# Delta chunk steps: residual sums moved to GpSimd, the second sequence's norm spread over steps two to four

### What is the reference?

```python
def step(S, inputs):
    q_t, k_t, v_t, g_t, b_t = inputs
    S = S * jnp.exp(g_t)[..., None, None]
    kv = jnp.einsum('bhk,bhkv->bhv', k_t, S)
    u = b_t[..., None] * (v_t - kv)
    S = S + jnp.einsum('bhk,bhv->bhkv', k_t, u)
    o_t = jnp.einsum('bhk,bhkv->bhv', q_t * scale, S)
    return (S, o_t)
...
x = x + _layernorm(_L0_attn_ref(_layernorm(x, axis=-1), ...), axis=-1)
x = x + _layernorm(_L0_ffn_ref(_layernorm(x, axis=-1), L0_ffn_W_fc, L0_ffn_W_proj), axis=-1)
```

### What was edited?

The residual sums of `prv` leave VectorE's first step for GpSimd, between its decay rows and its squares. VectorE's norm of the sequence two ahead, four operations behind step two, becomes two behind step two, one behind step three and one behind step four. VectorE waits for the sums ahead of the first of them; in the last trip ScalarE waits for them ahead of its copies into the same buffer. The sums of the last sequence stay on VectorE.

```diff
@@ ScalarE, end of the last trip
                 if last:
                     for k in range(GC):
                         cut_output(i, k, RING[k])
+                    if not first:
+                        wait(act, post.x_done, prv)
                     for t in range(TT):
                         copy_output(i, t, LAST_OUT[t])
@@ GpSimd
+            def post_add(i):
+                pool.wait_ge(res_loaded, 16 * (i + 1) if isinstance(i, int) else i[0] * 16 + 16 * (i[1] + 1))
+                for t in range(TT):
+                    wait(pool, post.y_read, i, t + 1)
+                    pool.tensor_tensor(x_res[:, t, :], x_res[:, t, :], post.tmp[:, t, :], ALU.add).then_inc(post.x_done.sem, 1)
...
                 for c in range(TT):
                     if not last and c + 1 < TT:
                         decay_rows(nxt, c + 1)
+                    if not first and c == 0:
+                        post_add(prv)
                     squares(i, c)
@@ VectorE
                     output(i, c)
                     if not last:
                         attention_blocks(nxt, c)
-                    if not first and c == 0:
-                        post_add(prv)
-                    if ahead and c == 1:
-                        normalise(at(i, 2))
+                    if ahead:
+                        for t in ((), (0, 1), (2,), (3,))[c]:
+                            if t == 0 and not first:
+                                wait(dve, post.x_done, prv)
+                            ln.apply(dve, at(i, 2), t)
                     if c + 1 < TT:
                         square_sum(i, c)
```

### What did one profiled run look like?

How to read it: one execution, slowest core, us unless ns; L and a number is a source line. 1 busy time by engine, 2 the same in 40 slices (tenths; PEclk the granted TensorE clock), 3 DMA queues, 4 the chain that set the end, 5 groups by cost and what they waited for, 6 DMA issues and landing times. The chain is left out here.

```text
span 3636.4 us, 70836 instructions
## 1 busy us (share of the span) xinstructions
PE 3136.3 (86%) x28608; PEld 1789.6 (49%) x28608; DVE 2145.2 (59%) x4148; ACT 1129.8 (31%) x2102; POOL 920.0 (25%) x716
## 2 busy tenths in 40 slices
PE   4799999999998637999988888888888589999998
PEld 2577767677677503444434443444344234444443
DVE  4555755756654367888886666676667472333322
ACT  3134232332341144333333334333443232222221
POOL 0111211311211106777762111111111051111111
PEclk9899899999997558999999899999999899999999
DMA  2000110100000042000000000000000140000000
GB/s 87 13 13 2 37 36 3 36 10 29 25 2 25 24 153 90 0 0 0 0 1 21 1 2 1 2 2 2 1 2 1 36 109 13 12 12 12 12 12 24
DMA packets 40880, 78.24 MB, mean 22 GB/s; under 512 B 4104, under 2 KB 8968, under 8 KB 40584
## 3 DMA queue, kind: packets, MB, share of 16 engines
q1 hardware_dynamic: 40584, 74.06, 6.3%
HBM read 57.27 MB, written 16.78 MB: 20 GB/s over the span
## 5 line engine op out<-in xcount | busy, mean ns | idle before, releaser
L2622 DVE SCALAR_TENSOR_TENSOR fp_h<-fp_up,fp_silu 128x512 f32<-128x512 f32 x88 | 60.8, 691 | 395.2 <-PE fp_up L2511 199.6
L2129 ACT ACTIVATE ra_prob<-ra_t 128x512 f32<-128x512 f32 (+3 forms) x512 | 196.7, 438 | 167.1 <-PE ra_t L2008 163.5
L2239 DVE TENSOR_REDUCE ra_mx<-ra_s 128x1 f32<-128x128 f32 x448 | 194.1, 474 | 85.0 <-PE ra_s L1983 81.0
L2580 POOL TENSOR_TENSOR fp_h_lo<-fp_h,fp_h_hi 128x512 f16<-128x512 f32 x88 | 108.3, 1231 | 516.5 <-ACT fp_h_hi L2557 516.5
L1190 DVE SCALAR_TENSOR_TENSOR da_acc<-da_b,da_taps,da_acc 128x511 f32<-128x511 f32 (+2 forms) x216 | 160.3, 744 | 117.7 <-ACT da_acc L909 112.0
L1629 PE MATMUL tf_y<-tf_w,tf_h_hi 128*128 128x512 bf16 x512 | 195.3, 381 | 32.7 <-DVE tf_h_lo L1752 32.5
L1650 PE MATMUL tf_z<-io_xT_hi,tf_w 128*128 128x512 f16 x512 | 195.6, 382 | 9.9 <-PEq L1487 9.9
L1705 POOL TENSOR_TENSOR tf_sq<-tf_h 128x512 f32<-128x512 f32 x120 | 178.6, 1488 | 85.8 <-DVE tf_h L1747 84.6
L1651 PE MATMUL tf_z<-io_xT_lo,tf_w 128*128 128x512 f16 x512 | 195.4, 382 | 0.0
L1630 PE MATMUL tf_y<-tf_w,tf_h_lo 128*128 128x512 bf16 x512 | 194.7, 380 | 0.0
L2509 PE MATMUL fp_gate<-io_xT_hi,fp_w_hi 128*128 128x512 f16 x352 | 135.3, 384 | 45.1 <-POOL fp_w_lo L2433 24.0
(11 more groups left out here) (379 smaller groups left out, 8184.8 us busy)
## 6 DMA issues: line engine op xcount, KB each, us to landing
fp_words<-fp_words SPq DMA_DIRECT2D x33, 256.0 KB
da_x_in<-x SPq DMA_DIRECT2D x8, 1024.0 KB, 5.5
da_x_res<-x SPq DMA_DIRECT2D x8, 1024.0 KB, 5.5
mixed<-da_x_res SPq DMA_DIRECT2D x8, 1024.0 KB, 4.3
io_x<-mixed SPq DMA_DIRECT2D x8, 1024.0 KB, 13.4
out<-io_x SPq DMA_DIRECT2D x8, 1024.0 KB, 4.3
fp_scl<-fp_scales SPq DMA_DIRECT2D x33, 128.0 KB
tq_stage<-W_fc_T SPq DMA_DIRECT2D x16, 256.0 KB, 5.1
```

The lines of the kernel that those rows point to most:

```text
L2129: act.activation(wedge(j, e, k), t_ps[step(j, k, e) % RING][:, k * P:T], ACT.Exp, scale=SCORE_SCALE).then_inc(ev["exp_done"].sem, 1)
L2239: dve.reduce_max(mx[:, j % 2, t, e:e + 1], banks[e][:, 0:(t + 1) * P], AX).then_inc(ev["mx_ready"].sem, 1)
```

### How fast was the old version?

| | |
|---|---|
| median of three runs | 3637.9 us (3635.45 to 3652.6) |
| profiled execution, time and span | 3638.45 us, span 3636.4 us |
| busy share, TensorE / VectorE / ScalarE / GpSimd | 86% / 59% / 31% / 25% |
| residual sums `da_x_res` (L285, VectorE) | 32, median 679 ns, longest 1656 ns |
| norm of the input `da_ln_x` (L200, VectorE) | 32, median 540 ns, longest 1776 ns |

### What happened to the run time?

Change in run time: -0.45%.

| | before | after |
|---|---|---|
| median, 20 runs each | 3643.05 us (3627.83 to 3654.43) | 3629.01 us (3612.06 to 3640.2) |
| ratio | | 0.9955, 95% interval 0.9941 to 0.997 |
| profiled execution, time and span | 3638.45 us, 3636.4 us | 3630.08 us, 3628.0 us |

The kernel became 0.45% faster, about 16 us by the ratio. The two profiled executions are 8.4 us apart; one execution of either kernel scatters by more than that, so the traces are used for where time went and the medians for how much.

A forecast was written before the change was run, and what follows sets the result against it. Chains across engines in the four chunk steps ending each delta trip were taken as the bound, VectorE's work delaying each next right side. Five trips at 4 us plus 5 from the seventh, little elsewhere: 26 us, giving 3612 us, range 3590 to 3640.

The forecast's parts named there:

- more than half a per cent: Whole kernel: faster by over 0.5%, given a chance of 0.60.
- the case given 0.29: Whole kernel: time within 0.5% of the kernel before, chance 0.29.
- The waits behind the outputs bound the steps: Chunk steps ending each delta trip: VectorE work behind an output delays the next right side; about 3 us back in steps two and three each.
- the two norm operations left behind step two: Norm work behind step two: expected to take about 1.1 us, with about 0.5 us each behind steps three and four.
- GpSimd has the time: GpSimd after its decay rows: four adds of about 1.4 us, some 5.6 us in all, end before it is wanted.
- VectorE stalls behind GpSimd, 1.5 to 2.5 us: Step one: VectorE operations on SBUF alone stand still until GpSimd's ends; 1.5 to 2.5 us charged for right side and neighbours.
- The last norm operation holds back all transposes, 2.5 us: Trip's end: all four transposed chunks wait for the last norm operation, three more at 0.66 us plus 0.5, some 2.5 us.
- the allowance for low clock that moves: Middle trip: gain cut from about 6 us to 4, because low clock may move rather than vanish.
- The sum of 6 us for a middle trip: Middle trip's net gain: 3.5 + 6 + 1 - 2 - 2.5, about 6 us.
- The seventh trip, put at 5 us: Seventh trip: a gain of 5 us, beside five middle trips at 4 us each and little from the rest.
- The rival named: Stalls and late transposes empty TensorE, low clock hits the opening products; six trips lose 2 us each, 3650 us; no separate chance.

### Why was the prediction right in direction and too large in size?

Forecast were 3612 us within 3590 to 3640, some 26 us of gain, and 0.60 on more than half a per cent. Measured were 3629.01 us, a ratio of 0.9955: faster, inside the range, but under half a per cent, the case given 0.29. The range reached from 48 us faster to 2 us slower than the 3637.9 us it started from, so that the time lies inside it says little for the sum. That sum is for a trip of the first layer, which ends in four chained steps.

- **The waits behind the outputs bound the steps: right.** With the adds and most of the norm out of the way, steps two and three came to 10.5 and 9.4 us at full clock, from 14.6 and 12.2 us on average over five middle trips. That is 6.9 us a trip, and the main source of the gain. One small term was off: the two norm operations left behind step two met a GpSimd operation again and took 1.84 us in the traced trip, not 1.1.
- **GpSimd has the time: right.** Its four adds took 5.23 us in the traced trip and ended 7.5 us before it was wanted again.
- **VectorE stalls behind GpSimd, 1.5 to 2.5 us: the mechanism right, the size near.** TensorE's solve in step one began 4.9 or 6.1 us after a fixed VectorE operation ahead of the step (the reciprocal of the coefficients), against 3.9 to 4.1 before: 1 or 2 us later. The Trainium skill, SBUF — State Buffer, section "SBUF: two separate sides", calls the port pair of VectorE and GpSimd an exclusive lock: of a VectorE operation with two SBUF inputs and a GpSimd operation that reads SBUF, the one that starts first has it for its whole length. The trace agrees: the right side, which the solve waits for and which has two SBUF inputs, took 1.64 us against 0.56, while its neighbour reading PSUM kept 0.56 us. With the adds cut to 8 of 512 columns the right side was back at 0.56 us.
- **The last norm operation holds back all transposes, 2.5 us: right, and undersized.** The stretch from step four into the next trip took 15.15 us against 11.75 undisturbed, 3.4 us. With idle matmuls on TensorE it took 13.52 us at full clock in four of five trips, so about 1.8 us are the wait and 1.6 us the clock, which the term had left out. With that one operation moved behind step three it was back at 11.75 us, and the kernel took 3614.6 us.
- **The step that failed: the allowance for low clock that moves.** The sum of 6 us for a middle trip was cut to 4 "because low clock may move rather than vanish". That is too little: the low clock moved into step one. In the sum step one came out 1.5 us shorter, the adds' 3.5 us out and 2 us of stalls in. It ran at 0.58 to 0.70 instead and took 14.15 us on average, 2 us longer than with the adds in it, and the wait ahead of it grew by 1 us. When twenty idle matmuls filled TensorE's wait there, and twenty more at the opening of the next trip, step one took 10.46 us and the kernel 3615.08 us, although the stalls stayed and the solve even began 0.6 us later on average: 3.7 us a trip were clock, not stall. Per middle trip 6.9 us were won in steps two and three, and 1.0 ahead of step one, 2.0 in it and 2.8 at the trip's end were lost: 1.2 us net in the profiled pair, not 4. The seventh trip, put at 5 us, gave 2.0. That pair is 8.4 us apart and the medians 14, so the net is good to a factor of about two; step one's loss stood in all five trips.

The main cause of the outcome, stated outright: the change took VectorE's waits off steps two and three and gave most of that back by making two new waits, ahead of step one's solve and ahead of the next trip's transposes, which empty TensorE and pull its clock down there instead. Three runs that each took away one part of this were all some 14 to 15 us faster than the change by their medians: one with the adds cut to 8 of 512 columns, which leaves out most of the residual sum (3614.05 us), one with the last norm operation moved behind step three (3614.6), and one with TensorE's waits filled by idle matmuls (3615.08). By their ratios to the kernel before, 0.9907, 0.9917 and 0.9907 against 0.9955, it is 14 to 18 us. The Trainium skill, TensorE: Matmul & The Clock Gate, section "What's actually happening", says that the clock is throttled by default and released by activity; the filled waits agree, with 0.96 instead of 0.66 in step one and 1.00 instead of 0.89 at the opening of the same trip.

The rival named, that the stalls leave TensorE as empty as the adds did and the time rises to 3650 us, had the mechanism right and the balance wrong: two steps were freed, and one step and one opening were lost.

What stays open: the shares of the two halves. The sums on GpSimd alone gave a ratio of 0.9974 (0.9957 to 0.9991) and the spread norm alone 0.9968 (0.9952 to 0.9985); the intervals overlap each other and the whole change's. Open too is which idle stretch of TensorE is enough to lower the clock: the same 1.3 us ahead of step one's solve stood before a step at full clock and before one at 0.58.

### What carries over to other kernels?

Before moving work off a chain, list what the new engine's operation will stand in front of: on GpSimd, the VectorE operations with all inputs in SBUF that run at the same time. Here three such operations were each held up by 1.0 to 1.1 us, one of them in only two trips of six. Price a wait of TensorE by the granted clock of the steps behind it as well as by its own length: here the stalls ahead of step one's solve cost 1 to 2 us and the clock some 3.7 us more. Where work is spread to fill several small holes, look at the last piece first: one 0.54 us operation at the end held back sixteen transposes and cost 3.4 us in the traced trip.

### What did the hardware show that was not expected?

- A VectorE operation can get in between two of GpSimd's back-to-back operations. In six trips of the changed kernel the right side took 1.64 and 1.65 us in two and 0.56 us in four, while the state's decay right behind it took 1.41 to 1.43 us every time.
- The clock fell after idle stretches of TensorE that differ little from ones after which it held: with the adds cut to slivers, 1.35 us ahead of the solve left step one at 1.00 (9.37 us), and 1.49 us in a later trip went with 0.61 (14.77 us). In the kernel before, 1.33 us left step one at 1.00 (12.12 us); in a trip of the changed kernel the same 1.33 us went with 0.58 (13.89 us), the clock having fallen ahead of the step (0.69).
- Low clock that is cured in one place can show up in another: with TensorE fed in step one and at the opening, step three took 12.55 us at 0.73 in three of five trips, against 9.35 us in all five with the change as it was.
